# Attention tail: the merge and the result bank of one output part, and the order of the last sums

## The edit

Part 7, the last of the three-quarter parts, has its product in bank 3, a bank of a score unit, instead of bank 7; part 11, which has bank 3 as well, waits until part 7 has been finished. On TensorE the merge of part 7 comes ahead of the last two value rounds, its first product ahead of the transposes back, and the merges and products of the last parts alternate. ScalarE copies that merge out before it drains the last block. On VectorE each add of parts 8 to 11 comes right behind its own finish. The adds of VectorE count on a semaphore of their own, and each waits for GpSimd's add of the same tile instead of for all of them.

```diff
+OWN = TAIL
   PE:
-          "ooVVVVmbomoomommooo",
+          "ooVVmVVobomomomomoo",
   ACT:
-           "...EEEDmmmmm",
+           "...EEEmDmmmm",
   DVE:
-           "...jbfbffbfffaaffaa",
+           "...jbfbffbffafafafa",
...
-            "add": of_parts[TAIL:],          (VectorE)
+            "add": of_parts[OWN:],
-            "add": of_tiles,                 (GpSimd)
+            "add": of_parts[:OWN],
...
+LAST_MISC = TAIL - 1
 def takes_misc(kind, *args):
     if kind == "out":
-        return args[0] < TAIL and args[1] == PARTS[args[0]][1]
+        return args[0] < LAST_MISC and args[1] == PARTS[args[0]][1]
...
         def out_bank(k):
-            return MISC_BANK if k < TAIL else k - TAIL
+            return MISC_BANK if k < LAST_MISC else (k - TAIL) % SPAN
...
             def write(t):
-                sp.wait_ge(summed, (TAIL + PART_TILES.index(t) if t in PART_TILES else FULL_TILES.index(t)) + 1)
+                k = TAIL + PART_TILES.index(t) if t in PART_TILES else FULL_TILES.index(t)
+                if k < OWN:
+                    sp.wait_ge(summed, k + 1)
+                else:
+                    sp.wait_ge(own_summed, k - OWN + 1)
...
             def finish(k):
                 dve.wait_ge(projected, k + 1)
-                wait(dve, summed, k - 1)
+                wait(dve, summed, min(k - 1, OWN))
+                wait(dve, own_summed, k - 1 - OWN)
...
             def add(k):
                 dve.wait_ge(gated_done, k + 1)
-                dve.wait_ge(summed, TAIL)
+                dve.wait_ge(summed, k - SPAN + 1)
                 dve.tensor_tensor(x_ring[:, t % SPAN, :], gated[:, k % 2, :], x_ring[:, t % SPAN, :],
-                                  ALU.add).then_inc(summed, 1)
+                                  ALU.add).then_inc(own_summed, 1)
...
             def project_out(k, c):
-                    if k < TAIL:
+                    if k < LAST_MISC:
                         misc_free("out", k, c)
+                    elif k == LAST_MISC:
+                        pe.wait_ge(exp_done, len(SCORES))
+                        pe.wait_ge(max_taken, len(MAXES))
+                    elif out_bank(k) == out_bank(LAST_MISC):
+                        pe.wait_ge(gated_done, LAST_MISC + 1)
```

More of the change, by code:

```diff
@@ L125 @@
           "MSoSMVSMSVSMSVrMSVVMMSVSMbSSMVSSMVSMSVSSMVSSSMVVVSSSbVSrSSVVmSSSooSSVVSSSVoSVVmSSSVbVSSoooSSSVVmSSSo"
-          "ooVVVVmbomoomommooo",
+          "ooVVmVVobomomomomoo",
     "ACT": "dnxdndxnddxnxdnndxdvxsvqnnvxxsqksqkvqksksvqkvswkqrwvwrsqkvwEqEEEErEEEEEEsDgErEEEEEEDgrEEEDErEEEDEkEE"
            "ErEEgEEErDEEgEEEDgEEEEEErDEEgEEEDEEEgEEErEEEEEEEEEDEgEEEEmErEEEEEEEErEDmEEEEEEEEEEEErEDEmEEEEEEEEEEE"
-           "ErDmEEEEEEEEEEEEEEEDErEEEEEEEEEEEEDEEErEEEmEEEEEEEEEDmEEEEEEEEmEEEDmmmmm",
+           "ErDmEEEEEEEEEEEEEEEDErEEEEEEEEEEEEDEEErEEEmEEEEEEEEEDmEEEEEEEEmEEEmDmmmm",
     "DVE": "mimimimmiiRmmimRiikqRcskqRkqsqkRsskMMRMqMkMMMMMqMMMRMMkMqRMMMMMqMMMMMMgMMMbMMMMMgMMbMMkMbMMMbMMMMMMg"
            "MMMMMMMMgMbMMMMMgjMMbMMMMMMMgMMbMMMMMMjgMMMMbMMMMMMMMjMgMMMMMbMMMMMMfMjMMMMMMbMMMMMMMMjMfMMMMMMMMbMM"
-           "MMMMjMfMMMMMMMbMMMMMMMMfMjMMMMMMMMMbMjbfbffbfffaaffaa",
+           "MMMMjMfMMMMMMMbMMMMMMMMfMjMMMMMMMMMbMjbfbffbffafafafa",
     "POOL": "rrrqrqrrqsqsrrkskkkkskkkkkkksskkkkkskkkskkkkkkkkskkkkskkkkskkkskkkkskaakkskakkkskkkkkkaskkkkkaakkkaa",
@@ L198, in sequences @@
             "finish": of_parts,
-            "add": of_parts[TAIL:],
+            "add": of_parts[OWN:],
         },
@@ L205, in sequences @@
             "quantise": of_chunks,
-            "add": of_tiles,
+            "add": of_parts[:OWN],
         },
@@ L383, in build @@
             sem, ("scored", "exp_done", "masked", "valued", "acc_drained", "acc_turned", "rden_done", "divided"))
-        merged, merge_copied, projected, gated_done, added, summed = map(
-            sem, ("merged", "merge_copied", "projected", "gated_done", "added", "summed"))
+        merged, merge_copied, projected, gated_done, summed, own_summed = map(
+            sem, ("merged", "merge_copied", "projected", "gated_done", "summed", "own_summed"))
         def heads(ap):
```

## The computation

```python
xn = layernorm(x)                                   # (1, 1024, 512)
q, k, v = rope(xn @ Wq), rope(xn @ Wk), xn @ Wv     # 32, 8 and 8 heads of 16
attn = softmax(causal(q @ k.T / 4))
s = (attn @ v) @ Wo
g = silu(xn @ ternary(weight).T)
out = x + s * g
```

## Baseline

| | |
|---|---|
| time, median of three runs | 350.76 us (348.26 to 353.0) |
| the profiled execution's own time | 350.19 us |
| its span | 348.5 us |
| TensorE busy | 334.7 us, 96% |
| VectorE busy | 261.5 us, 75% |
| ScalarE busy | 200.9 us, 58% |
| GpSimd busy | 81.6 us, 23% |
| TensorE in the last two of 40 slices | 8 and 3 tenths |
| granted TensorE clock, mean | 0.98 of full speed |

### One profiled run, no edit

One profiled execution on the slowest core, in us unless ns is written; L12 is line 12 of the kernel. 1 busy time (PEld: TensorE's weight loads), 2 busy tenths in 40 slices (PEclk: granted clock), 3 DMA queues, 4 the chain that ended last, 5 costly groups with the idle time before them and its releaser, 6 DMA issues.

```text
span 348.5 us, 6543 instructions
## 1 busy us (share of the span) xinstructions
PE 334.7 (96%) x2114; PEld 164.9 (47%) x2114; DVE 261.5 (75%) x733; ACT 200.9 (58%) x282; POOL 81.6 (23%) x131
## 2 busy tenths in 40 slices
PE   7999998998999999999999999999999999999983
PEld 7566677564344453444434444434344343443431
DVE  1788797788488879998998899998989987501016
ACT  3456523128456765345666674856757578998710
POOL 3033525223223322103201102105022020420421
PEclk9999999899599999999999999999999999999999
DMA  8710154000216222302200002113201201040003
GB/s 267 252 37 3 18 97 68 3 6 1 49 33 218 39 47 49 52 1 49 39 10 4 3 0 51 23 28 55 87 0 28 53 3 36 0 157 0 2 0 120
DMA packets 11967, 17.32 MB, mean 50 GB/s; under 512 B 2400, under 2 KB 4192, under 8 KB 11936
## 3 DMA queue, kind: packets, MB, share of 16 engines
q1 hardware_dynamic: 10592, 16.26, 19.4%
q10 hardware_dynamic: 1344, 0.66, 0.6%
HBM read 8.26 MB, written 2.36 MB: 30 GB/s over the span
## 4 chain that ended last, share of the span: by engine, by line
PE 83%; issue 8%; ACT 3%; DVE 2%; POOL 2%; POOLq 0%; DVEq 0%; ACTq 0%
PE bank L890 18%; PE bank L856 15%; PE bank L874 13%; PE bank L824 13%; PE bank L907 10%; PE bank L934 5%; PE bank L795 3%; PE bank L845 2%; PE bank L898 2%; ACT probs L608 1%; DVE bank L711 1%; POOL x_ring L544 1%; PE bank L803 1%; PE bank L865 1%; PE bank L833 1%
## 5 line engine op out<-in xcount | busy, mean ns | idle before, releaser
L608 ACT ACTIVATE probs<-bank 128x1024 f32<-128x1024 f32 (+2 forms) x160 | 145.6, 938 | 66.3 <-PE bank L874 65.5
L711 DVE CUSTOM_DVE_ANT_0 bank<-bank,causal 128x128 f32<-128x128 f32 (+3 forms) x256 | 118.4, 522 | 24.6 <-PE bank L856 24.1
L706 DVE TENSOR_REDUCE m_neg<-bank 128x2 f32<-128x1024 f32 x64 | 77.1, 1223 | 8.4 <-PE bank L856 7.8
L890 PE MATMUL bank<-probs,v_all 128*32 128x512 f32 (+3 forms) x768 | 78.0, 499 | 0.0
L537 POOL TENSOR_SCALAR_AFFINE_SELECT probs<-probs 128x512 f32<-128x512 f32 x64 | 40.5, 636 | 158.4 <-ACT probs L608 158.4
L856 PE MATMUL bank<-kst,qst 48*128 48x512 f32 (+3 forms) x384 | 67.3, 393 | 2.8 <-ACT probs L608 1.3
L874 PE MATMUL bank<-qst,kst 50*128 50x512 f32 (+3 forms) x384 | 67.8, 393 | 1.6 <-DVE m_neg L711 0.8
L874 PEld LDWEIGHTS bank<-qst,kst 50*128 50x128 f32 x384 | 35.5, 189 | 44.8 <-issue 42.5
L856 PEld LDWEIGHTS bank<-kst,qst 48*128 48x128 f32 x384 | 34.8, 187 | 43.5 <-issue 40.7
L824 PE MATMUL bank<-w_qkv,xnT 128*128 128x256 f32 (+1 forms) x128 | 47.2, 506 | 0.9 <-ACT xnT L568 0.9
L711 DVE DVE_READ_ACCUMULATOR2_ANT m_neg<- 128x1 f32 x256 | 36.3, 142 | 0.0
(11 more groups left out here) (67 smaller groups left out, 222.1 us busy)
## 6 DMA issues: line engine op xcount, KB each, us to landing
x_ring<-L_attn_x SPq DMA_DIRECT2D x16, 256.0 KB, 2.9
qst<-q_high SPq DMA_DIRECT2D x64, 64.0 KB, 2.3
qst<-q_low SPq DMA_DIRECT2D x32, 64.0 KB, 2.3
out<-x_ring SPq DMA_DIRECT2D x8, 256.0 KB, 2.1
w_qkv<-L_attn_Wq SPq DMA_DIRECT2D x4, 256.0 KB, 5.5
probs<-L_ffn_weight SPq DMA_DIRECT2D x1, 1024.0 KB, 8.9
w_qkv<-L_attn_Wo SPq DMA_DIRECT2D x1, 1024.0 KB, 5.3
qst<-m_home SPq DMA_DIRECT2D x32, 8.0 KB
```

The costliest lines, as they stand in the source:

```text
L608: act.activation(to, pair_view(b, p, w), ACT.Exp, scale=SM_SCALE).then_inc(exp_done, 1)
L706: dve.tensor_reduce(to, pair_view(b, p, w), AX.X, ALU.max, negate=True).then_inc(max_taken, 1)
L711: last = dve.tensor_tensor_reduce(scores, scores, causal[:, W - w:W], -1.0, -LOWEST, ALU.add, ALU.min, accum_out=to[:, i, r:r + 1])
L890: last = pe.matmul(bank[j * 2 * HD:(j + 1) * 2 * HD, ACC_BANK, W - w:W], v_all[:, g, kt, :], probs[:, r % PROBS, j, W - w:W], start=(kt == ...
```

## Forecast, written ahead of the run

A chain through several engines was taken to bound the kernel's end, not TensorE's throughput. Covering 1.61 us of waits, then 5.3 us on VectorE, ends the last add near 344.1 instead of 345.86: gain 1.7 us, forecast 349.1 us (347.2 to 350.9).

## Timing with the edit

The kernel now needs 0.61% less time.

| | before | after |
|---|---|---|
| time, median | 348.91 us (346.38 to 353.0, 20 runs) | 345.54 us (344.84 to 349.26, 20 runs) |
| ratio after to before | | 0.9939, 95% interval 0.9911 to 0.9967 |
| profiled execution, its span | 350.19, 348.5 us | 345.31, 343.6 us |
| TensorE busy | 334.7 us | 331.3 us |
| granted TensorE clock, mean | 0.98 | 0.99 |

The kernel became faster by 0.6%, which is 2.1 us of 348.91 (0.0061 x 348.91), with 1.2 to 3.1 us by the interval; the two medians are 3.37 us apart. The kernel before has now 20 runs where three were known ahead; their median is 1.85 us lower than that of the three. The two spans differ by 4.9 us, more than any of these, so the first question is where in the execution that lies.

What follows compares the result with a forecast made beforehand.

Steps and rivals of the forecast that it cites:

- the level: Time of the kernel before from which the gain was taken: 350.76 us, median of three runs lying between 348.26 and 353.0.
- The first product can run while ScalarE drains, the second while VectorE divides; the two waits are covered.: Kernel's end, TensorE: part 7's products fill waits of 0.71 and 0.90 us, 1.61 together; part 8's finish begins near 338.8, not 340.40.
- Four finishes and four adds, 5.3 us.: Behind part 8's finish VectorE is the limit: 4 x 1.33 = 5.3 us, last add ending near 344.1 instead of 345.86.
- The wait of part 9's finish for GpSimd's add (0.48 us): VectorE at the end: this wait goes, since part 7's finish and GpSimd's add come about 1.7 us earlier.
- Everything up to the last value rounds is unchanged: Kernel ahead of its end: the change alters nothing there, so the 1.7 us gain comes only from the end.
- a gain that holds nothing but waits: Kernel's end: same work left, only waits covered; gain 1.7 us, 0.5% of the time.
- The rival by which it becomes slower, 352.1 us: Kernel's end: merge delays rounds and drain 0.55 us, four adds pay some 0.2 us each, no waits won; slower by over 2%: 0.01.

## Looking back

### Why the prediction was wrong in its size and right in its mechanism

The forecast was 349.1 us (347.2 to 350.9), a gain of 1.7 us. Measured were 345.54 us, below the range, and a gain of 2.1 us by the ratio (1.2 to 3.1) and 3.4 us between the medians. The forecast gain lies inside that interval; what failed is the level from which it was taken off, and, as far as the runs show, the price of an idle time. Either alone would have left the time in the range, if at its lower end: the true level with the forecast gain gives 347.2 us (348.91 less 1.7), the forecast level with the gain between the medians 347.4 (350.76 less 3.37).

**The main cause of the gain.** Part 7's merge ahead of the last value rounds, and its product in a bank of its own, cover two idle times of TensorE (0.71 us for the drain and the copy, 0.90 us for the division). First, and shown, the chain at the end gets shorter: from the start of the last value rounds to the end of the last add it takes 13.07 us instead of 14.48, and about 0.1 us more is saved behind it (2.54 instead of 2.64 us to the end of the span), 1.5 us in all; the lowest times, 346.38 and 344.84 us, are 1.54 apart. Second, and less firmly, TensorE's clock can fall behind these idle times, and with them gone it fell there in neither of two profiled executions of the changed kernel: with both waits left as they were and TensorE only kept busy in them, the kernel before ran at 0.9959 of its time (0.9926 to 0.9992), about 1.4 us less. The two together are 2.9 us, inside the interval of the change, 1.2 to 3.1 us, and of its repetition, ratio 0.9922 (0.9885 to 0.9958), or 1.5 to 4.0 us.

**"The first product can run while ScalarE drains, the second while VectorE divides; the two waits are covered."** Right: in the trace of the changed kernel no such wait is left. Part 8's finish begins 7.47 us behind the start of the last value rounds, before 9.02: 1.55 us were won there, against 1.61 forecast. The bank is the larger half: with it alone and all old orders the stretch from the last value rounds to the last add took 13.50 us. With the early merge and the new order of the sums, but the product back in the shared bank, it took 14.78.

**"Four finishes and four adds, 5.3 us."** They took 5.60 us (335.46 to 341.06). The term was 0.3 us too small. The later pairs of a finish (the product with the gate) and its add follow each other 1.33 us apart, as forecast, which is in part luck: the forecast added the lengths of the instructions, and left out that an add which needs the finish just ahead of it starts 0.72 us behind it, where two finishes in a row start 0.6 us apart. The first pair took 1.54 us: the add of part 8 lasted 0.89 us instead of 0.69, and GpSimd's add of part 7 ran from 335.26 to 336.53 beside it. The Trainium skill, "GPSIMD Engine Reference", section "Specifications", says that GpSimd shares its SBUF interfaces with VectorE and that the two get in each other's way when a VectorE instruction has two inputs in SBUF. The slower add agrees: with VectorE's old order put back alone, the add of part 8 starts only when GpSimd's has ended (339.24 against 338.53 us), and the four adds took 0.68 us each. No run moved GpSimd's add alone, so this stays an explanation that was argued. The wait of part 9's finish for GpSimd's add (0.48 us) went, as forecast, but that and the sums right behind their products win nothing: with VectorE's old order that wait was back, and the last add ended 0.14 us sooner (12.93 us behind the start of the last value rounds).

**"Everything up to the last value rounds is unchanged", and a gain that holds nothing but waits.** As far as the runs show, this is where the gain was priced too low, by the second half above. The work is unchanged, but TensorE's clock is not the same in each execution, and the forecast priced idle time as the wait alone. In the repeated run of the unchanged kernel the clock fell to 0.50 right behind the two idle times, and the stretch from the last value rounds to the last add took 16.16 us instead of 14.48. The first profile of before, from which the forecast was made, did not have that fall, so it could not show the second half of the gain; but it did have TensorE busy 2.96 us of 4.00 between 56 and 60 us and then a clock of 0.72, which is the same mechanism: with small matmuls put into the gaps there, the clock stayed at 1.00 and the kernel before ran at 0.9911 of its time (0.9867 to 0.9954).

**The level.** This is the other step that failed, and the larger one: the time of the kernel before. A little more than half of the miss of 3.56 us (349.1 less 345.54) is not the gain at all. The forecast hung on 350.76 us, the median of three runs; over 20 runs the median before is 348.91, which is 1.85 us of it. Times of one kernel spread by 4 to 7 us, and the clock falls to half for a longer or shorter stretch: by the estimate of length times one less the clock, two profiled executions of the kernel before lost 6.80 and 3.44 us of work between 60 and 96 us. The median of three runs carries that, and the range allowed for it around a centre that was itself a draw. The Trainium skill, "TensorE: Matmul & The Clock Gate", section "Part 1: The HAM clock gate", says that the throttle's view of the engine runs free of the kernel's start, so that the same kernel meets it at a different phase each time. The runs agree: in 12 more runs of the unchanged kernel, whose ratio to the others is 0.9998 (0.9961 to 1.0035), the mean clock goes from 0.972 to 0.989.

**The rival by which it becomes slower, 352.1 us:** the early merge holds the value rounds and the drain back by 0.55 us, each add pays some 0.2 us right behind its finish, and nothing of the waits is won. The early merge does hold the drain back, by 0.61 us: it begins 3.04 us behind the start of the value rounds, before 2.43. It costs nothing, because the first product fills that time and the wait for part 7's copy is gone. A finish with its add right behind it takes 1.33 us, against 1.20 in the old order (four instructions that start about 0.6 us apart are two such pairs), so 0.13 us more and not 0.2.

**What stays open.** How often the clock falls at the end of the kernel before is not settled, and so the second half of the gain is known only as 0.3 to 2.6 us, from 12 runs. The 3.4 us between the first medians also hold how the early half-clock stretches happened to fall, which no run attributes to the change.

### What to carry to other kernels

An idle time of TensorE can cost twice: by the wait, and by what the clock does behind it, so look at the granted clock behind each idle gap in more than one execution before saying what filling it is worth. When a late product shares a bank with a step that waits for another engine, giving the product a bank whose users are done lets it fill that wait; moving work earlier without the bank gave nothing here. And a median of three runs of a kernel whose clock wanders is a draw: look at the spread and the lowest times, and compare stages of the trace instead of spans.

### What the runs showed of the hardware that was not expected

- Short idle times are enough: behind 0.71 and 0.90 us of idleness at the end, the clock fell to 0.50 in one profiled execution of the kernel before, and stayed at 1.00 through the same idle times in another.
- Fourteen small matmuls on zeros in the gaps between 56 and 84 us kept the clock at 1.00 from there to 110 us in the profiled execution, and the kernel before ran at 0.9911 of its time (0.9867 to 0.9954), about as much as the whole change gave (0.9939, 0.9911 to 0.9967).
- An add of two SBUF tensors on VectorE took 0.89 us instead of 0.69 where it began while GpSimd added two SBUF tensors as well; that the one slows the other was not isolated.
- On VectorE an add that needs the finish just ahead of it starts 0.72 us behind it, while two finishes in a row, 0.69 us long each, take 1.28 us together, so that the second starts about 0.6 us behind the first.
